# One reduction over two PSUM banks in place of a copy and an addition, and the mix two tiles earlier

## What was changed

The halves of the numerators were joined by two engines: ScalarE copied the second bank of `acc` to SBUF, and VectorE added the copy to the first bank. Now one VectorE reduction reads both banks, with the bank as the innermost axis. It waits for the last weighing of the step itself, and the semaphore `num_half` and ScalarE's wait for the step's last weighing are gone. In the order strings the mix goes from behind the 21st score tile of a step to behind the 19th (tile 18 counted from 0), ScalarE's rounding from behind the 22nd exponential to behind the 20th, VectorE's `a` from behind the 21st group of maxima to behind the 19th, `z` from the 24th to the 22nd and `y` from the 25th to the 24th.

```diff
-PE_STEP1 = ("P1 x x p x x x w x w x x w x S x w A x x w x T x w x x w x x w x x w x m x w x x w x x w x x w x x w "
+PE_STEP1 = ("P1 x x p x x x w x w x x w x S x w A x x w x T x w x x w x x w x m x w x x w x x w x x w x x w x x w "
              "r x x w")
-ACT_STEP1 = "e k e e e e e e e e e e e e e e e e e e e e e y e e e e e e e e r e e"
-DVE_STEP1 = "u u k u u u u u u u u n0 u c u u n1 u n2 u n3 u u u u u u a u u u z u y u u f u u u u u"
+ACT_STEP1 = "e e e e e e e e e e e e e e e e e e e e y e e e e e e e e e e r e e"
+DVE_STEP1 = "u u k u u u u u u u u n0 u c u u n1 u n2 u n3 u u u u a u u u z u u y u u u f u u u u u"
...
-        odd_num = upper_lower[:, 0, :]
...
-        num_half = sem("num_half")
...
-            def copy_num(b, c):
-                act.wait_ge(probs_used, pair_no(b, 1, c + 1, 4))
-                act.wait_ge(num_taken, b * NCH + (c + 1))
-                nc.scalar.copy(odd_num, acc[:, 1, :]).then_inc(num_half, 1)
...
             def take_num(b, c):
-                dve.wait_ge(num_half, b * NCH + (c + 1))
+                dve.wait_ge(probs_used, pair_no(b, 1, c + 1, 4))
                 dve.wait_ge(u_ready, step_no(b, 1, c) + 1)
-                v.tensor_tensor(wnum[:, :], acc[:, 0, :], odd_num, ALU.add).then_inc(num_taken, 1)
+                v.tensor_reduce(wnum[:, :], acc[:, :, :].rearrange("p h q -> p q h"), AX.X, ALU.add).then_inc(num_taken, 1)
```

More of the change, by code:

```diff
@@ L122 @@
 RINGS0 = [plan_ring0(b) for b in range(B)]
-PE_STEP1 = ("P1 x x p x x x w x w x x w x S x w A x x w x T x w x x w x x w x x w x m x w x x w x x w x x w x x w "
+PE_STEP1 = ("P1 x x p x x x w x w x x w x S x w A x x w x T x w x x w x x w x m x w x x w x x w x x w x x w x x w "
              "r x x w")
-ACT_STEP1 = "e k e e e e e e e e e e e e e e e e e e e e e y e e e e e e e e r e e"
-DVE_STEP1 = "u u k u u u u u u u u n0 u c u u n1 u n2 u n3 u u u u u u a u u u z u y u u f u u u u u"
-PE_LAST1 = ("P1 x x p x x x w x w x x w x S x w A x x w x T x w x x w x x w x x w x m x w x x w x x w x x w x x w "
+ACT_STEP1 = "e e e e e e e e e e e e e e e e e e e e y e e e e e e e e e e r e e"
+DVE_STEP1 = "u u k u u u u u u u u n0 u c u u n1 u n2 u n3 u u u u a u u u z u u y u u u f u u u u u"
+PE_LAST1 = ("P1 x x p x x x w x w x x w x S x w A x x w x T x w x x w x x w x m x w x x w x x w x x w x x w x x w "
              "x x w")
-ACT_LAST1 = "e k e e e e e e e e e e e e e e e e e e e e e y e e e e e e e e e e"
+ACT_LAST1 = "e e e e e e e e e e e e e e e e e e e e y e e e e e e e e e e e e"
 DVE_LAST1 = "k q1 n0 n1 n2 q3 n3 a q5 y q7"
@@ L1288, in attend1 @@
                         round_mix(b, c)
-                    elif kind == "k" and c:
-                        copy_num(b, c - 1)
                     elif kind == "r" and c + 1 < NCH:
@@ L1416, in _ @@
                     attend1(b, c, c % 2)
-                copy_num(b, NCH - 1)
                 for c in range(NCH):
```

## What the kernel has to compute

```python
def pam(x, wq, bq, wk, bk, wv, bv, gamma):
    N, Cc, H, W = x.shape
    L = H * W                      # 4096
    xf = x.reshape(N, Cc, L)
    q = jnp.einsum('oc,ncl->nlo', wq, xf) + bq
    k = jnp.einsum('oc,ncl->nol', wk, xf) + bk[:, None]
    energy = jnp.einsum('nlo,nom->nlm', q, k)
    attn = jax.nn.softmax(energy, axis=-1)
    v = jnp.einsum('oc,ncl->nol', wv, xf) + bv[:, None]
    out = jnp.einsum('ncm,nlm->ncl', v, attn).reshape(N, Cc, H, W)
    return gamma * out + x
p = bn_relu(conv3x3(x, w_pam1), ...)
p = pam(p, wq, bq, wk, bk, wv, bv, gamma_pa)
p = bn_relu(conv3x3(p, w_pam2), ...)
c = bn_relu(conv3x3(x, w_cam1), ...)
c = cam(c, gamma_ca)
c = bn_relu(conv3x3(c, w_cam2), ...)
out = jnp.einsum('oc,nchw->nohw', w_out, p + c) + b_out[None, :, None, None]
```

## Baseline

| | before |
|---|---|
| time, median of 3 | 896.6 us (896.4 to 976.59) |
| the profiled execution, its time / span | 896.53 us / 894.7 us |
| PE busy | 835.6 us (93%) |
| DVE busy | 652.4 us (73%) |
| ACT busy | 534.6 us (60%) |
| POOL busy | 527.6 us (59%) |
| granted TensorE clock, all cores | 0.971 to 0.976 |
| chain that ended last, by engine | PE 74%, DVE 12%, ACT 7%, issue 4% |

### One profiled run, no edit

The page is one execution under the profiler, slowest core; times in us unless marked ns, Lnnn a source line. Parts: engine busy times, 40 slices in busy tenths (PEclk is TensorE's granted clock), DMA queues, the critical chain, the costliest instruction groups (busy, mean ns, idle before and its releaser), DMA issues.

```text
span 894.7 us, 15583 instructions; the slowest of 8 cores (892.6 to 894.7 us)
## 1 busy us (share of the span) xinstructions
PE 835.6 (93%) x6100; PEld 381.7 (43%) x6100; DVE 652.4 (73%) x1190; ACT 534.6 (60%) x896; POOL 527.6 (59%) x321
## 2 busy tenths in 40 slices
PE   5899999899999999999989999998999999999997
PEld 2344465443333333334654435654333333333464
DVE  8678555788898889835677874568898889885543
ACT  6377633466676667675646774334766666667633
POOL 7422333289889888973310323344989888988400
PEclk9699999889999999999999999997999999999999
DMA  5000010000000000000000000000000000000001
GB/s 112 0 1 1 1 24 1 1 1 2 1 1 2 14 1 2 2 1 12 13 23 13 1 1 0 1 1 1 2 2 1 1 2 1 1 2 2 1 12 36
DMA packets 3449, 6.63 MB, mean 7 GB/s; under 512 B 1200, under 2 KB 1456, under 8 KB 3376
## 3 DMA queue, kind: packets, MB, share of 16 engines
q1 hardware_dynamic: 3152, 5.60, 2.8%
q10 hardware_dynamic: 224, 0.04, 0.0%
HBM read 3.54 MB, written 2.10 MB: 6 GB/s over the span
## 4 chain that ended last, share of the span: by engine, by line
PE 74%; DVE 12%; ACT 7%; issue 4%; POOL 2%; DMA 0%; ACTq 0%; DVEq 0%; POOLq 0%
PE work L658 29%; PE acc L658 29%; PE ring L658 15%; DVE mx L1489 5%; ACT probs L1247 4%; DVE mx L1545 1%; ACT x_in L1214 1%; DVE y_pad L1615 1%; POOL duos L607 1%; DVE c_pad L1618 1%; DVE keys L1760 1%; PE acc L992 1%; DVE pooled L1752 0%; DMA wi<-in_w_in 0%; DVE pooled L1524 0%
## 5 line engine op out<-in xcount | busy, mean ns | idle before, releaser
L1247 ACT ACTIVATE probs<-work 128x512 f32<-128x512 f32 x512 | 280.0, 598 | 127.4 <-PE work L658 123.9
L658 PE MATMUL acc<-probs,pt_ct 64*64 64x512 f32 x2048 | 289.7, 602 | 2.3 <-ACT probs L1247 0.6
L1489 DVE TENSOR_REDUCE mx<-ring 128x1 f32<-128x512 f32 x360 | 235.7, 680 | 65.0 <-PE ring L658 63.3
L607 POOL TENSOR_TENSOR duos<-probs 128x1024 f32<-128x1024 f32 x90 | 211.9, 2355 | 68.4 <-ACT probs L1247 51.6
L658 PE MATMUL work<-x_in,keys 64*64 64x512 bf16 x1024 | 169.6, 387 | 14.9 <-ACT probs L1247 12.5
L658 PE MATMUL ring<-keys,x_in 64*64 64x512 bf16 (+1 forms) x656 | 132.8, 398 | 8.4 <-DVE mx L1489 6.7
L1489 DVE TENSOR_REDUCE mx<-work 128x1 f32<-128x512 f32 x152 | 103.2, 679 | 14.4 <-PE work L658 13.7
L658 PEld LDWEIGHTS work<-x_in,keys 64*64 64x64 bf16 x1024 | 57.0, 107 | 126.0 <-ACT probs L1247 69.2
L658 PEld LDWEIGHTS acc<-probs,pt_ct 64*64 64x64 f32 x2048 | 83.4, 133 | 34.8 <-ACT probs L1247 23.4
L1545 DVE TENSOR_REDUCE mx<-ring 128x1 f32<-128x512 f32 x116 | 76.2, 687 | 17.8 <-PE ring L658 17.1
L658 PE MATMUL work<-y_pad,w 128*128 128x512 f32 x288 | 85.6, 432 | 2.2 <-DVE y_pad L1598 2.2
(11 more groups left out here) (180 smaller groups left out, 1089.5 us busy)
## 6 DMA issues: line engine op xcount, KB each, us to landing
x_in<-in_x SPq DMA_DIRECT2D x8, 256.0 KB, 4.4
out<-quads SPq DMA_DIRECT2D x16, 128.0 KB, 2.4
pc<-in_w_c SPq DMA_DIRECT2D x1, 576.0 KB, 5.6
pc<-in_w_c2p SPq DMA_DIRECT2D x1, 288.0 KB, 6.5
pc<-in_w_c2c SPq DMA_DIRECT2D x1, 288.0 KB, 7.2
idn<-in_ident SPq DMA_DIRECT2D x1, 64.0 KB, 5.5
wi<-in_w_in ACTq DMA_DIRECT2D x1, 32.0 KB, 4.1
proj_v<-in_w_v SPq DMA_DIRECT2D x2, 16.0 KB, 4.1
```

What stands on the lines that cost most here:

```text
L607: nc.gpsimd.tensor_tensor(duos[:, :, :], *halves, ALU.add).then_inc(duo_ready, 1)
L658: return nc.tensor.matmul(o, a, r, start=start, stop=stop)
L1247: nc.scalar.activation(probs[:, t % 8, :], score_bank(c, t), ACT.Exp).then_inc(exp_done, 1)
L1489: v.tensor_reduce(mx[:, par, lt, kc:kc + 1], bank, AX.X, ALU.max).then_inc(max_done, 1)
```

## Timing with the edit

Run time stayed within half a per cent, down by 0.22%.

The changed kernel takes 894.62 us, the kernel before 896.5 us (medians of 18 runs each). The ratio is 0.9978 with a 95% interval of 0.9972 to 0.9985: the kernel is 2.0 us faster, and the difference is clear of the noise, but small. In a few executions of most of the kernels the cores of one half of the chip, or both, got a lower clock and the time was 15 us or more longer; these count in the medians and not in the ratios. The forecast was 890.0 us in a range of 882.0 to 898.5 us. The range held the time, but the gain is less than a third of the one forecast.

A forecast was written before the change was run, and what follows sets the result against it. The prediction saw TensorE nearly full and VectorE nearly as much in sixteen attention steps of about 29.8 us. It took 3 to 13 us off 896.5 us: likeliest 890.0 us, range 882.0 to 898.5 us.

The forecast's parts named there:

- ScalarE's part: At each step boundary of the second layer's attention, ScalarE without its copy saves 0.2 to 0.5 us, 3 to 8 us over sixteen.
- That one reduction takes as long as copy and addition: At a step boundary, one VectorE reduction takes 1.22 to 1.3 us, 0 to 0.1 us less than the serial pair's 1.31 us.
- That VectorE's 0.52 us more falls into idle time: At a step boundary, VectorE works 0.52 us more, but where it stood idle 0.99 us.
- That order at the mix: Another maximum between the splits and the earlier mix free ring banks more evenly: 0 to 0.4 us a step, 0 to 5 us.
- The way to the other side: VectorE, already nearly full, sets the pace, so 0.52 us more in each of sixteen attention steps shows whole: 905 us.

## Looking back

### Why the prediction was wrong in its size

The forecast was 890.0 us, a gain of 6.5 us; the measured gain is 2.0 us, with the same direction. ScalarE's part, the larger one of the forecast, came out at 0.6 us, not clear of the noise. The main cause of what was measured: VectorE now reduces two groups of maxima and not one between its two splits of the mix (the spread). Added to the reduction, this saves 0.46 us in each of ten full steps; with it, and with the mix not moved, the kernel took 891.49 us, 0.9948 of the kernel before. The mix's move by two tiles then costs more in the last two steps of each image than it gives in the first five, 1.09 us an image in sum. With the mix moved back in the last step alone the kernel took 891.19 us, not 894.62 us.

- **That one reduction takes as long as copy and addition, 1.22 to 1.3 us.** Right, at the edge: 1.215 us in the median, and the path to the waiting weights is 0.09 us shorter. A maximum over 512 elements takes 0.68 us and this sum over 1,024 elements 1.215 us, so the added 512 elements cost 1.05 ns each; VectorE's plain addition of 1,024 elements takes 1.23 us. The Trainium skill ("VectorE: DVE Perf Modes", the perf-mode tier table) lists the reduction at its lowest rate for every kind of source, and the trace agrees in that the sum over two interleaved banks took no longer than the plain addition.
- **That ScalarE, freed of the copy, is worth 0.2 to 0.5 us a step, 3 to 8 us in all.** This is the step that failed. With the one reduction in place of copy and addition, and every order as before, the full steps went from 29.80 to 29.71 us, and the time from 896.31 to 895.68 us, a ratio of 0.9993 (0.9983 to 1.0004), not clear of no change. The 0.77 us that TensorE stood for the exponentials were counted as partly recoverable. They weren't: TensorE does its score tiles earlier and then stands 0.79 us at the accumulation, which can't start before the numerators are out. Its weights start 0.11 us behind the numerators' end in the kernel before and in the changed one, and 0.12 us behind with the copy alone gone. So the wait for the banks bound before, too, hidden behind the wait for ScalarE.
- **That VectorE's 0.52 us more falls into idle time.** Right in steps 1 to 6. In the last step of an image it doesn't: there the numerators stand behind VectorE's own group sums, that interval grew by 0.53 us with the copy alone gone (26.70 to 27.23 us), and the next image's first matmul waited 0.86 us for them in place of 0.33 us. So over an image's seven intervals the copy's removal came out at zero, 204.03 against 204.05 us. The forecast had not looked at the last step.
- **That order at the mix is worth 0 to 0.4 us a step, 0 to 5 us in all.** With the order alone changed, and copy and addition kept, the kernel took 1.4 us less, so the total lies in the bounds, by luck: it is what two larger terms leave that the forecast didn't have. In a full step the order gave more than forecast, 0.58 us (29.80 to 29.22 us). In the last two steps of an image it lost. The spread gives 0.46 us a full step and the earlier mix on top of it 0.10 us (29.25 to 29.15 us), but the earlier mix costs 0.50 us in the sixth step and 1.08 us in the last: 1.09 us an image in sum (202.82 against 201.73 us). Without the spread the earlier mix gives nothing in a full step (29.71 us both ways) and costs 1.35 and 1.07 us in the last two.
- **The term of the last two steps** wasn't in the sum at all, which counted sixteen steps alike, where ten are full. The change moved TensorE's and ScalarE's tokens in the last step, and left VectorE's order as it was. TensorE waited there 1.38 us for the normalised numerators in place of 0.29 us.
- **The sum and the range.** The terms add up to 3 to 13 us, 883.5 to 893.5 us, and don't hold the measured 894.62 us; the range does, as its upper end stands 5 us above them without a term. And 0.4 us in sixteen steps is 6.4 us, not 5. The two parts measured alone, 0.6 us for the reduction and 1.4 us for the order, add up to the measured 2.0 us.
- **The way to the other side** (0.52 us more VectorE work shows whole in sixteen steps, 905 us) did not come. It came only in the last step of each image, and in the second image it was made good behind it: with the copy alone gone six of eight cores took 47.3 us from their last numerators to the end, where seven took 47.8 us before.

Why the place of one split counts more than 0.59 us of an engine's work: VectorE takes its instructions in the order of the string, and TensorE, which has three ring banks for the maxima and two while the mix holds one, waits for a certain maximum. With one maximum between the splits that one stands behind the second split, and TensorE stood 0.73 us there with the copy alone gone and 0.82 us with the mix moved but the splits not spread; with two between, that matmul's row has no wait. The Trainium skill ("PSUM — Partial Sum Buffer", Engine vs sequencer instructions) says that VectorE's queue is strictly first in, first out; by that rule a maximum that is ready can't pass a split ahead of it, and the trace agrees, as the split into `y_pad` ran first, at 225.90 us in the kernel with the splits not spread, although the scores of the maximum behind it were ready at 224.90 us and TensorE waited for that maximum.

What stays open: why the sixth step loses 0.50 us with the earlier mix. TensorE makes the same 270 matmuls there with the same waits and is busy 27.30 us in place of 26.79 us, so the loss lies in how its matmuls run and not in a wait for another engine; no run isolates it.

### What to carry to other kernels

When a wait ends for two reasons at nearly the same time, taking one of them away gives nothing, and the reason that a trace names can be the wrong one: before counting an idle gap as a gain, ask what the next instruction in that engine's order waits for. In a loop whose last pass has its own order, cost the last pass by itself, and move a consumer only if its producer moves too. On an engine that works in order, what counts is which small operation stands ahead of the one somebody waits for; here the place of one 0.69 us operation was worth 4.6 us by the steps (0.46 us in ten of them) and 4.2 us by the times (895.68 against 891.49 us), and 16 removed copies of 0.59 us nothing clear of the noise.

### What the runs showed of the hardware

The eight cores agree to 0.06 us on each image's seven intervals, yet their spans in the changed kernel differ by 2.7 us:

```profile
core 0: 890.4 us, clock 0.974
core 1: 891.2 us, clock 0.970
core 2: 892.3 us, clock 0.970
core 3: 892.5 us, clock 0.970
...
core 5: 890.1 us, clock 0.974
```

The difference lies outside those steps. It takes 205.9 to 207.1 us to the end of the first numerators, 230.4 to 231.7 us from the first image's last numerators to the second's first, and 47.3 to 48.2 us from the last numerators to the end. In that last part cores 1 to 4 took 48.1 to 48.2 us, and cores 0, 5 and 7 47.3 us. The records of the granted clock have TensorE at 1.2 in place of 2.4 GHz for a last stretch before the end: from 884.7 to 886.4 us on, for 8.1 to 8.5 us, on cores 1 to 4, and from 887.6 to 887.9 us on, for 4.5 to 4.6 us, on cores 0, 5 and 7. Core 6 lies between, with 6.8 us at the lower clock and 47.5 us. With the spread and the mix not moved, all eight cores took 47.2 to 47.3 us. So about 0.9 us of the time of the slowest core goes with how long before the end that stretch begins.

In one profiled execution of each, on the slowest cores, this is most of what the intervals leave open. The order alone saves 2.7 us in the steps of both images against the kernel before, but its last part is 0.9 us longer (48.71 against 47.80 us) and the part between the images 0.4 us (231.63 against 231.24 us): 1.6 us in those two executions, 1.4 us by the medians. With the mix not moved the steps save 2 x 1.09 us against the whole change, the last part is 0.9 us shorter (47.25 against 48.12 us) and the part between the images 0.2 us: 3.1 us. What decides when the stretch begins was not tried.
